# W1's last row subtracted on TensorE, an earlier first group, and one scatter less ahead of attention's roots

### Which function is being tuned?

```python
def _moe(x, Wr, br, W1, b1, W2, b2):
    ...
    logits = xt @ Wr + br
    top_vals, top_idx = jax.lax.top_k(logits, TOP_K)
    ...
    gate = jax.nn.softmax(sparse_logits, axis=-1)
    h = jax.nn.relu(jnp.einsum('td,edh->teh', xt, W1) + b1)
    y = jnp.einsum('teh,ehd->ted', h, W2) + b2
    out = jnp.einsum('ted,te->td', y, gate)
...
x = x + 0.5 * _L0_ffn_ref(_layernorm(x, axis=-1), L0_ffn_Wr, L0_ffn_br, L0_ffn_W1, L0_ffn_b1, L0_ffn_W2, L0_ffn_b2)
x = x + _L0_attn_ref(_layernorm(x, axis=-1), L0_attn_Wq, L0_attn_Wk, L0_attn_Wv, L0_attn_Wo)
x = x + 0.5 * _L0_ffn_ref(_layernorm(x, axis=-1), L0_ffn_Wr, L0_ffn_br, L0_ffn_W1, L0_ffn_b1, L0_ffn_W2, L0_ffn_b2)
```

### What was edited?

At the start GpSimd no longer subtracts W1's last row, and the broadcast load of that row (2 MB) is gone. TensorE multiplies W1 by a constant matrix (the identity with a row of -1), and ScalarE and VectorE split the product from PSUM; b1 is split by itself and laid into the last rows of both parts by 16 small DMAs. VectorE places the first group before it finishes the scale of the other rows, and the low parts are taken in pairs between the groups. Most of GpSimd's constants come later: some behind the first normalisation, attention's masks behind the scatters. In attention, two of four scatters (one before) wait until behind the roots; the shares of local and global attention (`al`, `mden`, `mrec`, `ar`, `cr`) are all computed on VectorE, between the two halves of its transposes; ScalarE copies aT ahead of o_sb and takes the exponential of the first half before the shares' inputs.

```diff
-            sp.dma_start(w1_last[:, :, :], W1[:, D - 1:D, :].rearrange("e o h -> o e h").broadcast_to([P, E, H])
-                         ).then_inc(last_loaded, 16)
+            sp.dma_start(b1f[:, :], b1).then_inc(b1_loaded, 16)
             sp.dma_start(w2f[:, :, :, :], W2.rearrange("e (j p) d -> p e j d", p=P)).then_inc(w2_loaded, 16)
             for k, w in enumerate((Wq, Wk, Wv, Wo)):
...
-            sp.wait_ge(w1_loaded, 16)
-            sp.dma_start(w1f[D - 1:D, :, :], b1[None, :, :]).then_inc(b1_loaded, 16)
+            sp.wait_ge(b1_split, 2)
+            for k, w in enumerate((w1h, w1l)):
+                for e in range(E):
+                    sp.dma_start(w[D - 1:D, e, :], b1r[e:e + 1, k, :]).then_inc(b1_laid, 16)
...
+            pool.wait_ge(ln_done, 1)
+            for a, v in ((tri_e, 1.0), (b2hl, 0.0), (no_token, 0.0)):
+                nc.gpsimd.memset(a[:], v).then_inc(filled, 1)
...
+            def attention_consts():
+
+                for m in range(UNITS[0]):
+                    pool.wait_ge(group_scattered[m], 16 * TOPK * W[0])
...
-            def less_last_row():
-                pool.wait_ge(w1_loaded, 16)
-                pool.wait_ge(last_loaded, 16)
-                for e in range(E):
-                    nc.gpsimd.tensor_tensor(w1f[0:D - 1, e, :], w1f[0:D - 1, e, :], w1_last[0:D - 1, e, :], ALU.subtract
-                                            ).then_inc(w1_less, 1)
+                nc.gpsimd.memset(held[:, :], 0.0).then_inc(masks_done, 1)
 
             def attention_step(i, odd, fetch, project, middle, finish, route):
 
                 if project or route:
                     roots(i, project, route)
                 if 0 <= i - 3:
-                    scatter(1, i - 3, 1 - par(i, odd), 3, 4)
+                    scatter(1, i - 3, 1 - par(i, odd), LATE, 4)
...
                 if route:
-                    scatter(1, i - 2, par(i, odd), 0, 3)
+                    scatter(1, i - 2, par(i, odd), 0, LATE)
 
             def merge(b, u):
...
-                pool.wait_ge(ee_done, b + 1)
-                link(nc.gpsimd.tensor_tensor(al[:, :], o[:, :, HD], ee[:, 0, :], ALU.mult))
-                settle()
-                nc.gpsimd.tensor_tensor(mden[:, :], al[:, :], ee[:, 1, :], ALU.add).then_inc(mden_done, 1)
-                pool.wait_ge(mrec_done, b + 1)
-                link(nc.gpsimd.tensor_tensor(ar[:, :], ee[:, 0, :], mrec[:, :], ALU.mult))
-                link(nc.gpsimd.tensor_tensor(cr[:, :], ee[:, 1, :], mrec[:, :], ALU.mult))
-                settle()
-                if not (isinstance(b, int) and b == 0):
+                pool.wait_ge(shares_done, b + 1)
+                if b > 0:
                     pool.wait_ge(atT_full, b)
...
-            less_last_row()
             for m in range(UNITS[0]):
                 scatter(0, m, m % 2, 0, TOPK * W[0])
+            attention_consts()
             place_results()
...
             def high_weights(experts):
                 for e in experts:
-                    if e == 0:
-                        act.wait_ge(b1_loaded, 16)
-                    act.wait_ge(w1_less, e + 1)
-                    nc.scalar.activation(w1h[:, e, :], w1f[:, e, :], ACT.Copy, scale=W1SCALE).then_inc(wh_done, 1)
+                    act.wait_ge(w1_full, e + 1)
+                    nc.scalar.activation(w1h[0:D - 1, e, :], banks[6 + e % 2][0:D - 1, :], ACT.Copy, scale=W1SCALE
+                                         ).then_inc(wh_done, 1)
...
+                if project:
+                    act.wait_ge(aT_full, b + 1)
+                    nc.scalar.copy(aT[:, WIN:WIN + S], pj[0][:, 0:S]).then_inc(aT_done, 1)
                 if finish:
                     act.wait_ge(o_full, i)
                     nc.scalar.copy(o_sb[:, :], ob[:, 0:MT_AT + NM]).then_inc(ob_done, 1)
-                if project:
-                    act.wait_ge(aT_full, b + 1)
-                    nc.scalar.copy(aT[:, WIN:WIN + S], pj[0][:, 0:S]).then_inc(aT_done, 1)
...
+                if middle:
+                    weights(i, 0)
...
                 if middle:
-                    for h in range(2):
-                        act.wait_ge(sub_done, 2 * i + h + 1)
-                        half = prob[:, 16 * h:16 * h + 16, :]
-                        nc.scalar.activation(half, half, ACT.Exp).then_inc(exp_done, 1)
+                    weights(i, 1)
...
+            def weights(i, h):
+                act.wait_ge(sub_done, 2 * i + h + 1)
+                half = prob[:, 16 * h:16 * h + 16, :]
+                nc.scalar.activation(half, half, ACT.Exp).then_inc(exp_done, 1)
...
+            act.wait_ge(b1_loaded, 16)
+            nc.scalar.activation(b1r[:, 0, :], b1f[:, :], ACT.Copy, scale=W1SCALE).then_inc(b1_split, 1)
+            nc.scalar.activation(b2r[:, :, :], b2f[:, :, :], ACT.Copy, scale=W2SCALE).then_inc(b2_chain, 1)
...
+            def split_b1():
+                dve.wait_ge(b1_split, 1)
+                nc.vector.scalar_tensor_tensor(out=b1r[:, 1, :], in0=b1f[:, :], scalar=W1SCALE, in1=b1r[:, 0, :],
+                                               op0=ALU.mult, op1=ALU.subtract).then_inc(b1_split, 1)
 
...
-                    nc.vector.scalar_tensor_tensor(out=w1l[:, e, :], in0=w1f[:, e, :], scalar=W1SCALE, in1=w1h[:, e, :],
+                    nc.vector.scalar_tensor_tensor(out=w1l[0:D - 1, e, :], in0=banks[6 + e % 2][0:D - 1, :],
+                                                   scalar=W1SCALE, in1=w1h[0:D - 1, e, :],
                                                    op0=ALU.mult, op1=ALU.subtract).then_inc(wl_done, 1)
...
+            def turn_weights(i, h):
+                dve.wait_ge(exp_done, 2 * i + h + 1)
+                nc.vector.transpose(probT[:, 16 * h:16 * h + 16, :, :].rearrange("p n a q -> p (n a q)"),
+                                    prob[:, 16 * h:16 * h + 16, :].rearrange("p n c -> p (n c)")).then_inc(pt_done, 1)
+
+            def shares(b):
+
+                k = [b * SHARE_LINKS]
+
+                def link(ins):
+                    ins.then_inc(share_chain, 1)
+                    k[0] = k[0] + 1
+                    dve.wait_ge(share_chain, k[0])
+
+                o = o_sb[:, 0:O_N].rearrange("p (n e) -> p n e", e=HD + 1)
+                dve.wait_ge(ee_done, b + 1)
+                link(nc.vector.tensor_tensor(al[:, :], o[:, :, HD], ee[:, 0, :], ALU.mult))
+                link(nc.vector.tensor_tensor(mden[:, :], al[:, :], ee[:, 1, :], ALU.add))
+                link(nc.vector.reciprocal(mrec[:, :], mden[:, :]))
+                nc.vector.tensor_tensor(ar[:, :], ee[:, 0, :], mrec[:, :], ALU.mult)
+                nc.vector.tensor_tensor(cr[:, :], ee[:, 1, :], mrec[:, :], ALU.mult).then_inc(shares_done, 1)
...
                 if middle:
                     softmax_in(i)
+                if middle:
+                    if finish:
+                        dve.wait_ge(o_full, i)
+                    turn_weights(i, 0)
                 if finish:
-                    dve.wait_ge(mden_done, i)
-                    nc.vector.reciprocal(mrec[:, :], mden[:, :]).then_inc(mrec_done, 1)
+                    shares(i - 1)
                     dve.wait_ge(go_full, i)
                     nc.vector.tensor_tensor(g_out[:, :], gb[0:NH, 288:288 + D], headrow[:, :], ALU.mult
                                               ).then_inc(gm_done, 1)
                 if middle:
-                    if finish:
-                        dve.wait_ge(o_full, i)
-                    for h in range(2):
-                        dve.wait_ge(exp_done, 2 * i + h + 1)
-                        nc.vector.transpose(probT[:, 16 * h:16 * h + 16, :, :].rearrange("p n a q -> p (n a q)"),
-                                            prob[:, 16 * h:16 * h + 16, :].rearrange("p n c -> p (n c)")
-                                              ).then_inc(pt_done, 1)
+                    turn_weights(i, 1)
                 if project:
                     queries_keys(b, 1 - par(i, odd))
...
-            stats_to_scale(slice(0, W[0]), 0, first_stats(range(W[0])))
+            first, rest = slice(0, W[0]), slice(W[0], NT)
+            stats_to_variance(first, 0, first_stats(range(W[0])))
+            variance_to_scale(first, 0)
...
+            stats_to_variance(rest, 1, later)
             choose(0, 0, 0, logits(0))
-            stats_to_scale(slice(W[0], NT), 1, later)
             place(0)
-            first_norm(1)
-            first_norm(2)
+            variance_to_scale(rest, 1)
+            for m in range(1, UNITS[0]):
+                first_norm(m)
+            gates(0, 0, 0)
+            split_b1()
+            low_weights(range(0, 2))
             choose(0, 1, 1, logits(1))
-            first_norm(3)
+            low_weights(range(2, 4))
             place(1)
-            gates(0, 0, 0)
-            choose(0, 2, 0, logits(2))
-            low_weights(range(0, 1))
-            place(2)
-            gates(0, 1, 1)
-            choose(0, 3, 1, logits(3))
```

(149 more changed lines are left out.)

29 lines of the change are left out of this document (8 added, 21 removed).

### What does the profiler show before the change?

How to read it: one execution, slowest core, us unless ns; L and a number is a source line. 1 busy time by engine, 2 the same in 40 slices (tenths; PEclk the granted TensorE clock), 3 DMA queues, 4 the chain that set the end, 5 groups by cost and what they waited for, 6 DMA issues and landing times.

```text
span 758.7 us, 25552 instructions
## 1 busy us (share of the span) xinstructions
PE 548.8 (72%) x9796; PEld 462.3 (61%) x9812; DVE 540.1 (71%) x1512; ACT 329.1 (43%) x819; POOL 433.6 (57%) x735
## 2 busy tenths in 40 slices
PE   1273089999964778787877788778854799999900
PEld 1263078899963566566666666656643588888900
DVE  7966977677742778777777788777764587777734
ACT  1132044454522556565455545666631445555500
POOL 8677878800115556777666777765466356666620
PEclk9999999999995999999899999999976799999965
DMA  7711135323311000110001111100000343333257
GB/s 236 223 46 53 55 104 167 103 86 89 88 53 32 23 17 20 27 31 27 27 23 31 31 28 30 32 26 13 14 19 23 81 116 101 87 85 86 68 150 199
DMA packets 66459, 52.19 MB, mean 69 GB/s; under 512 B 7493, under 2 KB 58949, under 8 KB 66343
## 3 DMA queue, kind: packets, MB, share of 16 engines
q1 hardware_dynamic: 57704, 32.78, 15.6%
q0 software_dynamic: 8640, 17.78, 7.5%
HBM read 27.38 MB, written 23.15 MB: 67 GB/s over the span
## 4 chain that ended last, share of the span: by engine, by line
PE 46%; POOL 15%; DVE 14%; ACT 14%; issue 7%; DMA 3%; SPq 1%; POOLq 0%; DVEq 0%
POOL dispatch_rows L651 6%; PE psum L1626 5%; PE psum L1648 5%; PE psum L1628 4%; PE psum L1649 4%; PE psum L1647 4%; PE psum L1627 4%; PE psum L1556 3%; PE psum L1591 3%; ACT vbd L823 2%; PE psum L1559 2%; POOL v_root L622 2%; ACT w1f L774 2%; PE psum L1615 2%; PE psum L1563 2%
## 5 line engine op out<-in xcount | busy, mean ns | idle before, releaser
L1277 DVE SCALAR_TENSOR_TENSOR rl<-psum,rh 128x512 f16<-128x512 f32 x156 | 104.6, 690 | 40.8 <-ACT rh L878 40.8
L1649 PE MATMUL psum<-w2h,rl 128*128 x624 | 116.0, 219 | 0.0
L1648 PE MATMUL psum<-w2l,rh 128*128 x624 | 115.9, 219 | 0.0
L878 ACT ACTIVATE rh<-psum 128x512 f16<-128x512 f32 x156 | 93.1, 597 | 49.1 <-PE psum L1628 44.7
L1647 PE MATMUL psum<-w2h,rh 128*128 x624 | 113.2, 219 | 0.0
L709 POOL DMA_INDIRECT result_rows<-ysb,y_row x78 | 74.7, 957 | 51.7 <-DVE ysb L1294 39.2
L1626 PE MATMUL psum<-gh,w1h 128*128 128x256 f16 x312 | 87.1, 279 | 14.0 <-DVE gl L1272 12.1
L651 POOL DMA_INDIRECT dispatch_rows<-xn,slot_i x64 | 64.1, 1002 | 50.4 <-ACT xn L864 37.9
L1627 PE MATMUL psum<-gl,w1h 128*128 128x256 f16 x312 | 86.5, 277 | 0.0
L1628 PE MATMUL psum<-gh,w1l 128*128 128x256 f16 x312 | 86.3, 277 | 0.0
L651 POOL DMA_INDIRECT first_rows<-xn,slot_i x64 | 70.0, 1094 | 23.0 <-issue 18.9
(11 more groups left out here) (264 smaller groups left out, 1438.1 us busy)
## 6 DMA issues: line engine op xcount, KB each, us to landing
xg<-dispatch_rows SPq DMA_DIRECT2D x39, 130.0 KB
xg<-first_rows SPq DMA_DIRECT2D x39, 128.0 KB
expert_rows<-ysb SPq DMA_DIRECT2D x39, 128.0 KB
xn<-result_rows SPq DMA_DIRECT2D x32, 128.0 KB, 2.8
xres<-in_L_attn_x_dram SPq DMA_DIRECT2D x4, 512.0 KB, 6.1
w1f<-in_L_ffn_W_dram SPq DMA_DIRECT2D x1, 2048.0 KB, 8.3
w_last<-in_L_ffn_W_dram SPq DMA_DIRECT2D x1, 2048.0 KB, 14.1
out_dram<-xres SPq DMA_DIRECT2D x4, 512.0 KB, 3.5
```

The costliest lines, as they stand in the source:

```text
L878: nc.scalar.activation(rh[:, u, 2 * h:2 * h + 2, :], z[2 * u + h].rearrange("p (j s) -> p j s", s=SLOT_T), ACT.Relu).then_inc(rh_done, 1)
L1277: nc.vector.scalar_tensor_tensor(out=rl[:, u, 2 * h:2 * h + 2, :].rearrange("p j s -> p (j s)"), in0=z[2 * u + h], scalar=0.0, in1=rh[:, u ...
L1648: nc.tensor.matmul(o, rh[:, u, j, a], wl, start=False, stop=False)
L1649: last = nc.tensor.matmul(o, rl[:, u, j, a], wh, start=False, stop=(j == HC - 1))
```

### What were the times without the change?

| what | before |
|---|---|
| median of 3 runs | 763.82 us (760.28 to 765.71) |
| profiled execution | 760.41 us, span 758.7 us |
| first expert matmul of the first mixture | 96.19 us from the span's start |
| TensorE busy from 100 to 220 us | 116.99 of 120 us |
| GpSimd busy from 100 to 220 us | 43.51 of 120 us |
| one steady attention step (from root to root, 304.72 to 325.01 us) | 20.3 us |
| busy over the span: TensorE, VectorE, ScalarE, GpSimd | 548.8, 540.1, 329.1, 433.6 us |

### Faster or slower?

Faster: a run takes 3.4% less time than it did.

The changed kernel takes 737.88 us (median of 4 runs, 732.91 to 739.77) beside 762.05 us for the kernel before: ratio 0.9656, 95% interval 0.9615 to 0.9697, so 3.4% faster. The profiled execution took 732.91 us, its span is 731.2 us.

What follows compares the result with a forecast made beforehand. The prediction took VectorE's queue to bound the start-up and GpSimd's scatters ahead of the roots to delay attention's steps: 763.8 - 17 (start-up) - 18 (attention) = 729 us, range 716 to 745 us.

Steps and rivals of the forecast that it cites:

- The start-up's term: Start-up: the first tile of experts comes at 79 us instead of 96.19, 17 us less, carried through by a nearly full TensorE.
- The mechanism: Start-up: the first tile waits for VectorE, which reaches its `gl` only after its whole queue of routing, tables and weight splits.
- the first scatter: Start-up: expected at about 28 us instead of 39.17, with the subtraction on TensorE and the first group placed early.
- two of VectorE's waits for TensorE: Start-up, rest of VectorE's queue: weight splits fill two waits of 3 to 4 us, so they go.
- GpSimd's work in the 120 us behind the first tile: Behind the scatters: about 35 of 120 us needed, the rest idle, so attention's constants fit there.
- Attention's term: Attention: about 1.2 us less per step of 20.3 us, in some 15 steps, 18 us.
- The third scatter ahead of the roots: Attention, GpSimd's queue: with two scatters ahead instead of three, the roots start 1.25 us sooner per step.
- The roots do start as the statistics come: Attention: roots, at 451.12 us before, start when their statistics are ready, at 449.87 us; 1.25 us less.
- the price of the shares: Attention, VectorE: four more small operations, about 0.9 us, fit in 1.50 us of slack before `g_neg`, keeping most of the gain.
- the earlier copy of aT: Attention: the copy of aT moves ahead of that of o_sb, another 0.3 us less per step.
- The other side: Attention's transposes, queries and keys delayed 2 us in each of 16 steps, start-up gaining only 10 us: near 775 us.

### Why was the prediction right in its time and wrong in its parts?

**The main cause is the start-up.** The first expert matmul comes at 72.82 us instead of 96.19, 23.4 us sooner; behind it TensorE is busy for 117.55 of 120 us, and the next stretch takes 128.6 us in both kernels, so nothing is lost. With the new start-up and attention left as it was, the kernel took 738.26 us; the full change took 737.88 us.

**The start-up's term was too small: 17 us forecast, 23.4 measured.** The mechanism was right: VectorE's queue set the first tile. Two runs and what is left over divide the 23.4 us:

- VectorE's new order alone (the first group placed ahead of the other rows' scale, the low parts in pairs between the groups), put into the kernel before, brought the first matmul to 90.00 us: 6.2 us.
- Cutting the subtraction on GpSimd to one column as well brought it to 83.47 us: 6.5 us. Beside the full subtraction many of VectorE's small operations took 1.0 to 1.3 us, without it 0.2 us. Reductions stayed at 0.22 us beside it. The Trainium skill (SBUF — State Buffer, section "Who interferes with whom") states that VectorE and GpSimd share a pair of ports, that an operation of VectorE with two inputs in SBUF contends with a GpSimd operation that reads SBUF, and that a reduction doesn't; here the products of two SBUF tiles stretched (1.02 and 1.29 us) and the reductions did not, so the trace agrees. Operations with a single input tile stretched too, `half` to 1.20 us.
- The other 10.7 us, to 72.82, are the rest of the change together: the constants behind the first normalisation, TensorE's order, and TensorE's own subtraction. No run took these apart. The traces show 3.8 us that the first group's placing comes sooner (23.48 us, instead of 27.24 with the subtraction cut), with the constants out of VectorE's way, and two waits for TensorE, of 3.15 and 3.09 us, that are gone.

The forecast was short on both sides of the first scatter. Up to it, 11 us were forecast and 13.5 measured; the forecast left out the constants. One of VectorE's operations took 1.80 us beside a memset of GpSimd before the change, and 0.17 us after it (VectorE and GpSimd before, VectorE after):

```profile
7.08 1.80 DVE L283 TENSOR_SCALAR mean<-mean 128x8 f32<-128x8 f32 x1
...
6.60 2.25 POOL L497 MEMSET vbd<- 128x2592 f32 x1
...
7.07 0.17 DVE L284 TENSOR_SCALAR mean<-mean 128x8 f32<-128x8 f32 x1
```

From the first scatter to the first tile, 6 us were forecast and 9.9 measured (57.02 us before, 47.12 after). The forecast took two of VectorE's waits for TensorE out of that stretch; the kernel before had three, and the changed kernel has none:

```profile
46.36 0.22 DVE L1118 COPY lg<-psum 128x64 f32<-128x64 f32 x1 [3.27 <-PE psum L1591]
...
55.37 0.23 DVE L1149 TENSOR_TENSOR places<-psum,taken 128x64 f32<-128x64 f32 x1 [3.42 <-PE psum L1606]
...
66.87 0.23 DVE L1149 TENSOR_TENSOR places<-psum,taken 128x64 f32<-128x64 f32 x1 [4.35 <-PE psum L1606]
```

The forecast also put GpSimd's work in the 120 us behind the first tile at about 35 us; the kernel before shows 43.51 (100 to 220 us). That did no harm: with attention's constants there as well GpSimd was busy for 62.25 us and still waited 17.02 us before attention's first gather.

**Attention's term failed: 18 us forecast, 1 to 4 us measured.** Two of its steps hold. The third scatter ahead of the roots did end last: with it put back ahead of the roots, a step took 21.1 instead of 20.1 us. The roots do start as the statistics come, with 0.24 us of wait. The step that failed is the price of the shares (the weights of local and global attention): about 0.9 us more work for VectorE was to come out of 1.50 us that VectorE stood idle ahead of a later reduction (`g_neg`). Two things were wrong with it. That slack belonged to a step of 21.5 us, at a granted clock of 0.92; in a steady step of the same trace it was 0.36 us:

```profile
359.36 0.41 DVE L1060 TENSOR_REDUCE g_neg<-psum 16x1 f32<-16x256 f32 x1 [0.36 <-PE psum L1472]
```

And work put into an engine's queue costs at the place where it stands. The shares stand between two transposes that the query rows wait for, and TensorE's values wait for those: 7.7 us passed from the roots to the values, against 7.0 us with the shares back on GpSimd. These 0.7 us lie on the step's chain, ahead of the point where that slack comes. From the values to the next roots it is 9.3 us against 8.9; what these other 0.4 us are was not looked into. The 0.3 us forecast for the earlier copy of aT didn't reach the chain for the same reason: TensorE's first query products came 0.3 us sooner behind the roots, but its values waited for VectorE.

With the shares back on GpSimd, and all else of the change kept, a step took 18.94 us, attention 13.9 us less than with the new start-up alone, and the kernel 721.67 us, 16.6 us less (by medians from two chips). So most of the 18 us was there to be had, and moving the shares gave it back. How much of it is the scatter, the copy of aT or the earlier exponentials was not taken apart. That each added operation simply costs its length on a full VectorE is ruled out: with the same instructions there in another order, the shares behind the query rows, the values came 7.0 us behind the roots again, yet a step took 21.87 us and the kernel 757.23 us, since then GpSimd's merge, gathers and scatters waited for the shares. The gain was lost to what waits behind four small operations in VectorE's queue, and for their result.

**The time** of 737.88 us lies in the forecast range of 716 to 745 us by luck: a term too small by 6 us stood beside one too large by 14 to 17 us.

**The other side** (transposes, queries and keys delayed by 2 us a step beyond the scatter's gain) did not come in this kernel, where the rest of attention's part made a step 0.8 us longer and the scatter made it 1.1 us shorter. With the shares behind the query rows a step did become longer than before the change, by 1.6 us, but through GpSimd.

### What carries over to other kernels?

Before moving small operations to another engine, look at what stands behind them in that engine's queue and at who waits for their result: in this kernel four operations of about 0.9 us in all cost 12 to 16 us over the run on VectorE, which had 3 us of each 20 us step idle. Take slack from a typical step, not from one step alone, and ask for the granted clock of that step. A start-up that ends in one engine's queue is shortened by taking away whatever stretches or stops that queue, also an engine that only runs beside it.

### What did the runs show of the hardware?

One scatter of the kernel before took 8.95 us while VectorE ran twelve low parts of weights in a row (86.11 to 93.40 us); the others took 1.25 us at most:

```profile
85.30 8.95 POOL L651 DMA_INDIRECT first_rows<-xn,slot_i  x1 [0.30 <-issue]
```

In the changed kernel, with the low parts in fours and half of them read from PSUM, the longest is 1.71 us. Reading from PSUM isn't what keeps them short: with VectorE's new order alone, the low parts in fours and all read from SBUF, the longest is 1.50 us. What held that one scatter was not tried.
